# Small steps between eight sublayers: variance steps as pairs, keys squared ahead of centring, denominators in PSUM, heads turned between running sums

**Profiler page.** One profiled execution on the slowest core, in us unless ns is written; L12 is line 12 of the kernel. 1 busy time (PEld: TensorE's weight loads), 2 busy tenths in 40 slices (PEclk: granted clock), 3 DMA queues, 4 the chain that ended last, 5 costly groups with the idle time before them and its releaser, 6 DMA issues.

```text
span 367.7 us, 5918 instructions; the slowest of 8 cores (361.7 to 367.7 us)
## 1 busy us (share of the span) xinstructions
PE 310.1 (84%) x2262; PEld 230.2 (63%) x2262; DVE 227.3 (62%) x538; ACT 167.0 (45%) x320; POOL 137.0 (37%) x177
## 2 busy tenths in 40 slices
PE   2799889899999998979598868768789968999990
PEld 2477679775477798758365513446547636878780
DVE  5388744839779886664626869552749882240347
ACT  1364267639351255045633573945557221246430
POOL 2300330570964458060630022442335976045011
PEclk9899678989999999987989969996989996999996
DMA  6610029020000000005020000002542000000001
GB/s 181 181 50 4 0 84 254 7 88 0 0 4 2 0 2 4 2 1 137 1 86 2 0 2 0 2 1 67 188 139 91 2 0 1 2 0 0 2 14 43
DMA packets 13888, 15.08 MB, mean 41 GB/s; under 512 B 3490, under 2 KB 12708, under 8 KB 13604
## 3 DMA queue, kind: packets, MB, share of 16 engines
q1 hardware_dynamic: 12704, 14.41, 13.1%
q10 hardware_dynamic: 1156, 0.29, 0.4%
HBM read 14.17 MB, written 0.52 MB: 40 GB/s over the span
## 4 chain that ended last, share of the span: by engine, by line
PE 49%; POOL 14%; DVE 12%; issue 11%; ACT 10%; DMA 2%; ACTq 1%; POOLq 0%; DVEq 0%
POOL l_Bt L1361 4%; PE bank L1064 4%; PE bank L2450 4%; PE bank L2404 3%; PE bank L1072 3%; ACT l_wts L1989 3%; POOL l_tot L1348 2%; PE bank L283 2%; PE bank L2043 2%; PE bank L2111 2%; DMA arena<-l_bo_dram 2%; PE bank L1757 2%; PE bank L900 2%; PE bank L2084 2%; POOL grown L140 2%
## 5 line engine op out<-in xcount | busy, mean ns | idle before, releaser
L248 POOL TENSOR_TENSOR y_rstd<-y_var,minus_half 128x2 f32<-128x2 f32 x14 | 10.9, 778 | 101.2 <-DVE y_var L110 101.2
L1882 DVE TENSOR_SCALAR l_wts<-bank,l_k_norm 128x384 f32<-128x384 f32 (+2 forms) x64 | 30.2, 543 | 8.5 <-PE bank L2096 8.5
L1532 PEld LDWEIGHTS bank<-l_Ct,l_Bt 64*128 64x128 f32 x448 | 25.7, 188 | 4.2 <-issue 2.4
L1532 PE MATMUL bank<-l_Ct,l_Bt 64*128 64x64 f32 x448 | 26.7, 273 | 0.0
L1943 POOL TENSOR_SCALAR_AFFINE_SELECT l_wts<-l_wts 128x512 f32<-128x512 f32 (+1 forms) x12 | 9.2, 790 | 41.6 <-ACT l_wts L1989 38.6
L189 ACT ACTIVATE xn<-x,x_rstd 128x256 f32<-128x256 f32 x26 | 11.8, 500 | 23.4 <-POOL x_rstd L248 22.0
L98 DVE BATCH_NORM_STATS2 y_stats<-bank 128x6 f32<-128x256 f32 x20 | 8.1, 424 | 22.0 <-PE bank L2450 13.2
L1486 PE MATMUL bank<-xnT,arena 128*128 128x512 f32 x48 | 21.5, 596 | 0.0
L1361 POOL TENSOR_TENSOR l_Bt<-l_Bt,l_tot 128x512 f32<-128x512 f32 x12 | 13.4, 1119 | 18.6 <-PE bank L1532 18.6
L2330 POOL TENSOR_TENSOR l_kv_lo<-l_kv,l_kv_hi 128x1024 fp32r<-128x1024 f32 x7 | 16.6, 2372 | 9.4 <-ACT l_kv_hi L2366 9.4
L1262 DVE TENSOR_TENSOR l_Ct<-l_Ct,l_tot 128x512 f32<-128x512 f32 x12 | 15.9, 1322 | 5.6 <-issue 4.8
(11 more groups left out here) (284 smaller groups left out, 822.9 us busy)
## 6 DMA issues: line engine op xcount, KB each, us to landing
arena<-l_W_dram SPq DMA_DIRECT2D x4, 1024.0 KB, 8.4
arena<-l_W_in_dram SPq DMA_DIRECT2D x1, 2056.0 KB, 11.7
arena<-l_W_V_dram SPq DMA_DIRECT2D x1, 1024.0 KB, 6.7
arena<-l_W_O_dram SPq DMA_DIRECT2D x1, 1024.0 KB, 8.5
arena<-l_Wq_dram SPq DMA_DIRECT2D x2, 256.0 KB, 2.8
arena<-l_Wk_dram SPq DMA_DIRECT2D x2, 256.0 KB, 3.5
arena<-l_Wv_dram SPq DMA_DIRECT2D x2, 256.0 KB, 4.2
arena<-l_Wo_dram SPq DMA_DIRECT2D x2, 256.0 KB, 6.2
```

Of the source, the lines that this page charges most:

```text
L1532: mm = te.matmul(level_banks[i % 3][b][:, to:to + DS], Bt[r, p, q * P:(q + 1) * P], late[r], start=True, stop=True, skip_group_check=True)
L1882: ins = ve.tensor_scalar(wts[:, (2 * f + par) % GROUPS, k, cols(t)], core.bank[score_bank[m]][:, T_COL[t][0] - first:T_COL[t][0] - first + ...
```

**Timings so far.**

- median of 3 runs: 371.17 us (368.88 to 371.37)
- the profiled execution, its own time: 369.44 us
- its span on the slowest core: 367.7 us
- TensorE matmuls busy: 310.1 us (84%)
- VectorE busy: 227.3 us (62%)
- ScalarE busy: 167.0 us (45%)
- GpSimd busy: 137.0 us (37%)
- granted TensorE clock, 280 to 300 us: 1.00
- granted TensorE clock, 300 to 312 us: 0.72
- chain of waits: TensorE, GpSimd, VectorE, ScalarE: 49%, 14%, 12%, 10%

**Computes.**

```python
def _layernorm(x, axis=-1, eps=1e-05):
    m = jnp.mean(x, axis=axis, keepdims=True)
    v = jnp.var(x, axis=axis, keepdims=True)
    return (x - m) / jnp.sqrt(v + eps)

# mix
r = jax.nn.sigmoid(jnp.einsum('btc,dc->btd', xr, W_r))
k = jnp.einsum('btc,dc->btd', xk, W_k)
k_act = jnp.square(jax.nn.relu(k))
out = r * jnp.einsum('btc,dc->btd', k_act, W_v)

# angular attention, 16 heads of 64
q = jnp.tanh(q) * (PI / 4)
k = jnp.tanh(k) * (PI / 4)
cos_KV = jnp.cumsum(cos_k * V, axis=1)
sin_KV = jnp.cumsum(sin_k * V, axis=1)
heads = cos_q * cos_KV + sin_q * sin_KV
cos_K = jnp.cumsum(cos_k, axis=1)
sin_K = jnp.cumsum(sin_k, axis=1)
denom = cos_q * cos_K + sin_q * sin_K + EPS
heads = heads / denom
return jnp.einsum('deh,bthe->btd', W_O, heads)
```

**Patch.** The variance of the new `x` is computed by GpSimd on the two tiles of a half at once, in two-operand steps, the first of which no longer needs the covariance. The negated mean is made before the variance, and one semaphore serves both. In the mixes the second half's keys are activated before the first half's output is centred, and in the first mix the table of the exponential is loaded there instead of at the start of the distance attention. In the angular sublayer the denominators' intermediate results lie in PSUM, the first angles are taken before the second half of `x` is scaled, and the first two tiles of heads are turned ahead of the last running sum.

```diff
@@ -66,7 +66,6 @@
         self.rstd_ready = [self.sem(f"{side}_rstd_ready") for side in ("y", "x")]
         self.half_ready = self.sem("half_ready")
         self.cov_ready = self.sem("cov_ready")
-        self.minus_ready = self.sem("minus_ready")
         self.grow_step = self.sem("grow_step")
         self.centred_ready = self.sem("centred_ready")
         self.mean_moved = self.sem("mean_moved")
@@ -114,8 +113,7 @@
 
         eng.wait_ge(self.norm_step, moments)
         part = slice(2 * h, 2 * h + 2)
-        self.nc.vector.tensor_scalar(self.minus_mean[:, part], self.moments[0][:, part, 0], -1.0, None,
-                                     ALU.mult).then_inc(self.minus_ready, 1)
+        self.nc.vector.tensor_scalar(self.minus_mean[:, part], self.moments[0][:, part, 0], -1.0, None, ALU.mult)
 
     def covariances(self, n, h, source):
 
@@ -133,17 +131,18 @@
 
     def next_variance(self, eng, n, h):
 
-        gp, part, base = self.nc.gpsimd, slice(2 * h, 2 * h + 2), n * HALVES + h
-        eng.wait_ge(self.rstd_ready[0], base + 1)
-        eng.wait_ge(self.cov_ready, 3 * base + 3)
-        for t in tiles_of(h):
-            gp.tensor_scalar(self.grown[:, t:t + 1], self.moments[0][:, t, 1:2], self.rstd[0][:, t:t + 1],
-                             self.cross[:, t:t + 1], ALU.mult, ALU.add).then_inc(self.grow_step, 1)
-        for t in tiles_of(h):
-            eng.wait_ge(self.grow_step, n * TT + t + 1)
-            gp.tensor_scalar(self.x_var[:, t:t + 1], self.grown[:, t:t + 1], self.rstd[0][:, t:t + 1],
-                             self.x_var[:, t:t + 1], ALU.mult, ALU.add).then_inc(self.x_var_ready, 1)
-        eng.wait_ge(self.x_var_ready, 2 * base + 3)
+        gp, part, steps = self.nc.gpsimd, slice(2 * h, 2 * h + 2), 3 * (n * HALVES + h)
+        r, grown = self.rstd[0][:, part], self.grown[:, part]
+        eng.wait_ge(self.rstd_ready[0], n * HALVES + h + 1)
+        gp.tensor_tensor(grown, r, self.moments[0][:, part, 1], ALU.mult).then_inc(self.grow_step, 1)
+        eng.wait_ge(self.cov_ready, 3 * (n * HALVES + h) + 3)
+        eng.wait_ge(self.grow_step, steps + 1)
+        gp.tensor_tensor(grown, grown, self.cross[:, part], ALU.add).then_inc(self.grow_step, 1)
+        eng.wait_ge(self.grow_step, steps + 2)
+        gp.tensor_tensor(grown, grown, r, ALU.mult).then_inc(self.grow_step, 1)
+        eng.wait_ge(self.grow_step, steps + 3)
+        gp.tensor_tensor(self.x_var[:, part], self.x_var[:, part], grown, ALU.add).then_inc(self.x_var_ready, 1)
+        eng.wait_ge(self.x_var_ready, n * HALVES + h + 2)
         gp.tensor_scalar(self.var[1][:, part], self.x_var[:, part], EPS, None,
                          ALU.max).then_inc(self.var_ready[1], 1)
 
@@ -155,7 +154,7 @@
 
     def centre_on_scalar(self, eng, n, h, source, in_psum=True):
 
-        eng.wait_ge(self.minus_ready, n * HALVES + h + 1)
+        eng.wait_ge(self.var_ready[0], n * HALVES + h + 1)
         for t in tiles_of(h):
             if in_psum:
                 eng.wait_ge(self.cov_ready, 3 * (n * HALVES + h) + t % 2 + 1)
@@ -225,8 +224,8 @@
     def seam_moments(self, eng, n, h, source, made):
 
         moments = self.aggregate(eng, 0, h, self.statistics(0, h, source, made))
+        self.minus_means(eng, h, moments)
         self.variance(eng, 0, h, moments)
-        self.minus_means(eng, h, moments)
 
     def open_seam(self, eng, n, h, source, made):
 
@@ -1741,9 +1740,12 @@
             activate_keys(0)
             share_out(1)
             activate_gates(0)
+            activate_keys(1)
             core.centre_on_scalar(eng, n, 0, y_tile, in_psum=False)
-            activate_keys(1)
             activate_gates(1)
+            if n == 3:
+
+                core.preload(eng, ACT.Exp)
             core.norm_x_on_scalar(eng, n + 1, 0)
 
         @block.tensor
@@ -1998,7 +2000,6 @@
                     h = head(f, par, k)
                     sc.activation(v, v, ACT.Exp, scale=decay[:, h:h + 1]).then_inc(exp_ready, 1)
 
-            core.preload(eng, ACT.Exp)
             core.copy_turned(eng, n, 0)
             core.centre_on_scalar(eng, n - 1, 1, last_y, in_psum=False)
             core.norm_x_on_scalar(eng, n, 1)
@@ -2192,10 +2193,7 @@
         th = s.sb("th", [P, TT, 2 * H3])
         trig = s.sb("trig", [P, 2, TT, 2 * H3])
         cos, sin = trig[:, 0, :, :], trig[:, 1, :, :]
-        d1 = s.sb("d1", [P, TT, H3])
-        d2 = s.sb("d2", [P, TT, H3])
-        d3 = s.sb("d3", [P, TT, H3])
-        d4 = s.sb("d4", [P, TT, H3])
+        first_part = s.sb("den_first", [P, TT, H3])
         cos_q = s.sb("cos_q", [P, TT, H3])
         sin_q = s.sb("sin_q", [P, TT, H3])
         kv = [s.sb(f"kv{j}", [P, 2, HALF]) for j in range(2)]
@@ -2282,14 +2280,16 @@
                 eng.wait_ge(den_psum, h + 1)
                 half = slice(2 * h, 2 * h + 2)
                 sums = psQ[h][:, 128:128 + 4 * H3].rearrange("p (t j) -> p t j", t=2)
+                second_part, total, guarded, inverse = (psQ[h][:, 256 + 2 * H3 * k:256 + 2 * H3 * (k + 1)].rearrange(
+                    "p (t j) -> p t j", t=2) for k in range(4))
                 steps = [
-                    lambda: ve.tensor_tensor(d1[:, half, :], sums[:, :, 0:H3], cos[:, half, 0:H3], ALU.mult),
-                    lambda: ve.tensor_tensor(d2[:, half, :], sums[:, :, H3:2 * H3], sin[:, half, 0:H3], ALU.mult),
-                    lambda: ve.tensor_tensor(d3[:, half, :], d1[:, half, :], d2[:, half, :], ALU.add),
-                    lambda: ve.tensor_scalar_add(d4[:, half, :], d3[:, half, :], 1e-6),
-                    lambda: ve.reciprocal(d1[:, half, :], d4[:, half, :]),
-                    lambda: ve.tensor_tensor(cos_q[:, half, :], cos[:, half, 0:H3], d1[:, half, :], ALU.mult),
-                    lambda: ve.tensor_tensor(sin_q[:, half, :], sin[:, half, 0:H3], d1[:, half, :], ALU.mult),
+                    lambda: ve.tensor_tensor(first_part[:, half, :], sums[:, :, 0:H3], cos[:, half, 0:H3], ALU.mult),
+                    lambda: ve.tensor_tensor(second_part, sums[:, :, H3:2 * H3], sin[:, half, 0:H3], ALU.mult),
+                    lambda: ve.tensor_tensor(total, first_part[:, half, :], second_part, ALU.add),
+                    lambda: ve.tensor_scalar_add(guarded, total, 1e-6),
+                    lambda: ve.reciprocal(inverse, guarded),
+                    lambda: ve.tensor_tensor(cos_q[:, half, :], cos[:, half, 0:H3], inverse, ALU.mult),
+                    lambda: ve.tensor_tensor(sin_q[:, half, :], sin[:, half, 0:H3], inverse, ALU.mult),
                 ]
                 for k, step in enumerate(steps):
                     if k:
@@ -2365,24 +2365,29 @@
                     eng.wait_ge(cum_ready, m - 3)
                 nc.scalar.copy(kv_hi[t % 3][:, half, :, :], kv[m % 2][:, :, :]).then_inc(kv_hi_ready, 1)
 
-            core.copy_turned(eng, n, 0)
-            core.centre_on_scalar(eng, n - 1, 1, last_y, in_psum=False)
-            core.norm_x_on_scalar(eng, n, 1)
-            core.scratch_free(eng, n)
-            eng.wait_ge(core.half_ready, 2)
-            angles(0)
-            core.copy_turned(eng, n, 1)
-            rounded(0)
-            rounded(1)
-            angles(1)
-            for m in range(2, N):
-                rounded(m)
-            for t in range(TT):
+            def copy_heads(t):
                 if t >= 2:
                     eng.wait_ge(o_psum, t - 1)
                 for k in range(2):
                     eng.wait_ge(headsT_psum, 2 * t + k + 1)
                     nc.scalar.copy(headsT[:, t % 2, 4 * k:4 * k + 4, :], psT[k][:, :]).then_inc(headsT_ready, 1)
+
+            core.copy_turned(eng, n, 0)
+            core.centre_on_scalar(eng, n - 1, 1, last_y, in_psum=False)
+            core.scratch_free(eng, n)
+            eng.wait_ge(core.half_ready, 2)
+            angles(0)
+            core.norm_x_on_scalar(eng, n, 1)
+            core.copy_turned(eng, n, 1)
+            rounded(0)
+            rounded(1)
+            angles(1)
+            for m in range(2, N - 1):
+                rounded(m)
+            copy_heads(0)
+            rounded(N - 1)
+            for t in range(1, TT):
+                copy_heads(t)
             core.centre_on_scalar(eng, n, 0, y_tile)
             core.norm_x_on_scalar(eng, n + 1, 0)
 
@@ -2435,7 +2440,7 @@
                 if t:
                     eng.wait_ge(headsT_ready, 2 * t)
                 else:
-                    eng.wait_ge(den, DEN + 2)
+                    eng.wait_ge(den, 2 * DEN)
                 for k in range(8):
                     mm = nc.tensor.transpose(psT[k // 4][:, (k % 4) * P:(k % 4 + 1) * P],
                                              heads[:, t, k * P:(k + 1) * P], core.ident[:, :])
@@ -2444,8 +2449,7 @@
 
             def project(t):
                 eng.wait_ge(headsT_ready, 2 * t + 2)
-                if t == 0:
-                    eng.wait_ge(weighted, 2 * N)
+                eng.wait_ge(weighted, 2 * N - 3 + t)
                 for k in range(8):
```

(5 more changed lines are left out.)

**Estimate beforehand.** It took the kernel as one dependent chain of eight sublayers; seams 2.5 us, mixes 1.5 us and angular 7 us sum to 11 us, from 371.2 to 360.5 us, range 356 to 365.5.

**Effect.** New time over old: 0.961, so faster.

The changed kernel takes 354.75 us (median of 5 runs, 354.34 to 355.96). In the same session the kernel before takes 368.88 us (median of 5, 365.89 to 371.37). The ratio is 0.961 with a 95% interval of 0.955 to 0.968: 14.1 us less, faster. In some executions, whatever the kernel, the cores of one die show a lower granted clock and take longer; all times, ratios and means here leave these out, and so only one timed run is left of the kernel with the new seams alone and one of the kernel with the denominators in PSUM alone.

A forecast was written before the change was run, and what follows sets the result against it.

The forecast's parts named there:

- the term of the seams: Small vector and GpSimd steps between sublayers: 0.5 us saved at each of five seams on the path, 2.5 us.
- the wait for the squared keys: In the mixes, the second output's 1.89 us wait for keys behind the centring goes, twice; only a part arrives.
- the angular sublayer: Denominators in PSUM, heads turned between sums, clock and sooner angles: together 7 us saved.
- the denominators: Angular sublayer: steps in PSUM shrink to about 0.2 us, GpSimd's gaps close, last running sum comes 2.5 us sooner.
- turning heads between the running sums: Angular sublayer: turning two head tiles between sums removes 3.2 us between the last sum and the first projection.
- the clock: Angular sublayer: the last sums run at a granted clock of 0.72; a shorter gap gives back 1 us more.
- the earlier angles: Angular sublayer: angles sooner bring 0.3 us, as rounding still waits for the turned second half.
- The four steps behind the covariance: In a seam: four small pair steps, one the unchanged maximum, should take about 1.5 us; before, the stretch took 2.07 us.
- The mixes: Both mixes: part of the squared keys' wait, removed twice, and the table load leaving the path: together 1.5 us.
- the table load of 1.28 us: In the mixes term: the 1.28 us table load leaves the path once.
- The way to the other side: GpSimd pair steps cost 0.7 us each, seams lose 1 us each, head turning eats the angular gain: 373 us; slower by over 1% 0.02.

**Why the prediction was right in direction and too small in size.**

It forecast 360.5 us, 10.7 us less than the 371.17 us of the three runs of before; its terms add up to 11.0 us, which would give 360.2 us. Measured were 354.75 us, 14.1 us less than the 368.88 us of five runs. So 2.3 us of the distance lie in the median of before, and 3.5 us in the sum. The step that failed is the term of the seams: it had 2.5 us, and the new seam steps gave 5.1 us alone and 7.3 us on top of all other changes. A second step failed the other way, the wait for the squared keys in the mixes, which was read as partly on the path and was not.

**The main cause of the gain is the angular sublayer, 7.2 us of the 14.1 us, and it was predicted well.** With its changes alone the kernel took 361.25 us, a ratio of 0.981 (0.974 to 0.987); predicted were 7 us. The prediction gave 2.5 us to the denominators, 3.2 us to turning heads between the running sums, 1 us to the clock and 0.3 us to the earlier angles. At the same granted clock, from the sublayer's first `x_rstd` to its first projection, the denominators in PSUM alone gave 2.7 us (44.9 to 42.2 us) and the turning alone 2.8 us. All changes of the sublayer together gave 5.8 us, so 0.3 us are left for the angles; no run has them alone, and that this equals the forecast may be luck. The other 1.4 us of the 7.2 us are clock. In the kernel before TensorE ran at a granted clock of 0.50 on the slowest core from half way through the last sum but one, its matmuls 0.43 us apart; with the denominators in PSUM they start 0.23 us apart. That term is the least certain: six of eight cores of the changed kernel ran the stretch at 0.93 and reached the projection after 40.3 us, where the kernel with the angular changes alone did so after 39.1 us at 0.97.

The denominators' steps are short in PSUM because they no longer wait for GpSimd: 1.18 us and 1.94 us for steps of 32 columns that ended with GpSimd's instruction became 0.20 us and 0.19 us. GpSimd's own idle times behind them, 1.68 and 0.99 us, went with them. The Trainium skill, "SBUF — State Buffer", section "SBUF: two separate sides", says that a shared port pair is locked for a whole instruction by whichever starts first, a GpSimd instruction or one of VectorE that uses two ports, or that has two SBUF inputs while GpSimd reads SBUF. The trace agrees: the steps with two SBUF inputs and the scalar step from SBUF to SBUF were the long ones (0.83 to 1.94 us on the core read), while the reciprocal, with its one input, took 0.35 us with GpSimd working.

**The seams are the term that was mis-sized: 2.5 us predicted, 5.1 us measured with the new seam steps alone.** The sum had 0.5 us at each of five seams. Each first-half seam shortened by 0.70 to 0.84 us, the one ahead of the state space sublayer by 1.57 us. Six of seven were on the path, 5.4 us by their steps; the seventh was hidden under the projections, as predicted. The four steps behind the covariance were put at 1.5 us, and they took 1.3 us, since a pair step of 0.19 to 0.25 us starts about 0.3 us after the one ahead. That the slowest old seam was not read for itself cost another 0.8 us: two steps that took 0.65 to 0.82 us elsewhere took 1.48 us there. And the count was one seam short. The 5.1 us are the difference of the means over the cores, 363.9 to 358.8 us, and rest on one run.

**The mixes were predicted at 1.5 us, and with their order alone nothing came** (1.002, 0.999 to 1.005). The prediction read TensorE's wait of 1.89 us for the keys as partly on the path. It was a second half's wait beside the first half's seam: at the second mix, where it alone was removed, the next sublayer's first matmul came 6.20 us after the seam's `y_rstd` before and 6.22 us after it. The other part, the table load of 1.28 us, was rightly put on the path: without it the distance attention's first matmul came 0.6 to 0.9 us sooner. But its first 16 matmuls then ran at a granted clock of 0.61 to 0.69 on all eight cores, 5.3 to 6.0 us, where four cores of before had run them at 1.00 in 3.69 us. Why the clock fell there is open. Putting the old order back into the changed kernel cost 2.2 us in the mean of the cores.

**Whether the parts help one another is likely and not shown.** Alone they are worth 5.1, 0.4 and 7.2 us in the mean of the cores, 12.7 us; together 13.9 us, a difference within the scatter of single runs. Taken away from the changed kernel, the seams are worth 7.3 us instead of 5.1 us and the mixes 2.2 us instead of 0.4 us. The clock bears on that, and the prediction had no term for it outside the angular sublayer. The distance attention's stretch had a granted clock of 0.95 and lasted 62.7 to 63.3 us on six of eight cores of the changed kernel. With the new seams and the old mixes it had that clock on four of 16 cores (63.6 us), and in the seven profiled executions with the old seam steps on none of 56. Each kernel has one profiled execution, and what sets the clock stays open. Shorter idle time of TensorE alone is not it, at least ahead of the ternary MLP: with two more keep-warm matmuls the kernel was no faster (1.001), and on the three cores where they closed the idle time the ternary MLP ran at 0.86 to 0.92, while it ran at 1.00 on the two where 1.1 us were left.

**The way to the other side did not come.** Neither were pair steps as dear as the power step of 0.70 us, nor did turning heads ahead of the last values hold up the sums: alone it gave 3.5 us.

**What to carry to other kernels.**

Small steps on VectorE between long GpSimd instructions should keep their intermediate results in PSUM where the timeline shows that they end together with a GpSimd instruction. A wait of the busiest engine can be worth nothing while a chain of small steps beside it ends later: look for the instruction of the next stage that starts last, and for what it waits, as the copy behind the table load. Measure each part both alone and taken away, since the two can differ, and look at the clock of the work behind it, which can take back what a shorter path gives. Price small steps by the slowest place where each occurs, not by its median.

**What was not expected of the hardware.**

The same code ran at different clocks on the cores of one execution: the ternary MLP's stretch of before took 21.3 us at a granted clock of 1.00 and 24.2 us at 0.86. The cores with the longer idle time ahead of it were not the slow ones: after 1.55 us of it they ran at 1.00, after 0.36 to 0.44 us at 0.86. With the old seams it was at 1.00 on 30 of 56 cores in seven profiled executions, on all eight in one of them; with the new seams on 20 of 24. In the changed kernel's profiled execution the fastest core (344.0 us) had a mean granted clock of 0.962 and the slowest (354.2 us) one of 0.934, so the time of the slowest core also measures how the clocks fell out.

The state space sublayer kept its 90 us although the seam at its end is 0.8 us shorter. Most cores had one stretch at half clock in it in both kernels, on core 2 at 74 to 78 us before and at 134 to 138 us after, and it cost more in the second place. On cores at 1.00 throughout the sublayer took 89.5 us before and 88.5 us (one core) after.
